# Attention row sums: the diagonal block goes to TensorE by itself instead of into the accumulator

**Profiler page.** How to read it: one execution, slowest core, us unless ns; L and a number is a source line. 1 busy time by engine, 2 the same in 40 slices (tenths; PEclk the granted TensorE clock), 3 DMA queues, 4 the chain that set the end, 5 groups by cost and what they waited for, 6 DMA issues and landing times. The chain is left out here.

```text
span 1780.2 us, 26933 instructions
## 1 busy us (share of the span) xinstructions
PE 1497.2 (84%) x8683; PEld 1033.6 (58%) x8683; DVE 1202.7 (68%) x2724; ACT 797.4 (45%) x1384; POOL 1331.4 (75%) x1133
## 2 busy tenths in 40 slices
PE   4899999999999999999999998899976646543993
PEld 2455556666556766556766566788853313323993
DVE  6866766656766566766666631666569998994874
ACT  2245445345444335534344444434466766532431
POOL 5488988788988788988788876364668565866774
PEclk8699999999999999999999999999988878675997
DMA  6353433333331311312211203023466555543335
GB/s 176 68 97 71 93 72 72 84 72 84 72 84 42 79 37 37 72 37 54 66 36 43 66 13 73 16 60 97 113 164 165 126 142 122 133 124 100 88 103 157
DMA packets 130898, 151.74 MB, mean 85 GB/s; under 512 B 15827, under 2 KB 88927, under 8 KB 130760
## 3 DMA queue, kind: packets, MB, share of 16 engines
q1 hardware_dynamic: 123592, 135.40, 32.2%
q0 software_dynamic: 7168, 14.62, 2.8%
HBM read 65.56 MB, written 34.21 MB: 56 GB/s over the span
## 5 line engine op out<-in xcount | busy, mean ns | idle before, releaser
L843 DVE CUSTOM_DVE_ANT_0 ring<-ring,mask 128x128 f32<-128x128 f32 (+7 forms) x512 | 383.9, 769 | 187.1 <-PE ring L705 186.7
L929 ACT ACTIVATE prob<-ring 128x512 f32<-128x512 f32 x576 | 315.1, 597 | 298.9 <-PE ring L720 295.8
L983 POOL TENSOR_TENSOR acc<-acc,prob 128x512 f32<-128x512 f32 x272 | 353.2, 1298 | 73.2 <-ACT prob L929 49.5
L736 PE MATMUL ps_o<-prob,v 128*64 128x256 f32 x2304 | 282.3, 387 | 4.2 <-issue 3.8
L705 PE MATMUL ring<-k,x 128*128 128x512 f32 (+3 forms) x768 | 252.1, 408 | 36.4 <-ACT prob L929 21.9
L719 PE MATMUL ring<-x,k 128*128 128x512 f32 x576 | 258.0, 448 | 24.5 <-DVE neg_m L843 15.3
L720 PE MATMUL ring<-x,k 128*128 128x512 f32 x576 | 228.6, 397 | 0.0
L705 PEld LDWEIGHTS ring<-k,x 128*128 128x128 f32 x768 | 137.3, 198 | 145.5 <-ACT prob L929 51.4
L736 PEld LDWEIGHTS ps_o<-prob,v 128*64 128x64 f32 x2304 | 154.5, 137 | 106.6 <-issue 38.7
L3019 POOL TENSOR_TENSOR hc<-st,m_crep 128x1024 f32<-128x1024 f32 x64 | 149.5, 2338 | 79.8 <-DVE st L2705 69.8
L980 POOL TENSOR_TENSOR acc<-prob 128x512 f32<-128x512 f32 x144 | 184.8, 1283 | 7.8 <-ACT prob L929 6.4
(11 more groups left out here) (421 smaller groups left out, 2868.8 us busy)
## 6 DMA issues: line engine op xcount, KB each, us to landing
x<-other SPq DMA_DIRECT2D x256, 128.0 KB, 2.4
x_rep<-u_mem SPq DMA_DIRECT2D x64, 512.0 KB, 4.8
x<-rot SPq DMA_DIRECT2D x128, 128.0 KB, 2.4
sorted_in<-zeros SPq DMA_DIRECT2D x3, 1548.0 KB, 11.5
e_sorted<-sorted_in SPq DMA_DIRECT2D x18, 258.0 KB, 3.8
sorted_out<-e_hid SPq DMA_DIRECT2D x18, 256.0 KB, 2.4
slots_in<-zeros SPq DMA_DIRECT2D x2, 2192.0 KB, 14.9
c_rows<-slots_in SPq DMA_DIRECT2D x16, 274.0 KB, 3.1
```

Source lines behind the costliest of these rows:

```text
L736: mm = e.matmul(ps_o[s * D:(s + 1) * D, qb % 2 * 2 * P:(qb % 2 + 1) * 2 * P], v[g % 2][:, kb, :], prob[i % NPROB][:, s * 2 * P:(s + 1) * 2 ...
L843: e.tensor_tensor_reduce(ps, ps, mask_1[:, SEQ - n:SEQ], 1.0, -3.0 * NEG, ALU.add, ALU.min, neg_m[g % 2][:, c, h, qb % QPC:qb % QPC + 1]). ...
L929: e.activation(prob[i % NPROB][:, :], banks(("s2",) + key, BANK), ACT.Exp, scale=-1.0).then_inc(s2_exp.sem, 1)
L983: e.tensor_tensor(total[:, :], total[:, :], tile[:, :], ALU.add).then_inc(summed.sem, 1)
```

**Timings so far.**

- median time, us (3 executions): 1778.82 (1778.34 to 1778.95)
- profiled execution: its time and its span, us: 1781.95 and 1780.2
- PE (TensorE) busy, us: 1497.2 (84%)
- POOL (GpSimd) busy, us: 1331.4 (75%)
- DVE (VectorE) busy, us: 1202.7 (68%)
- ACT (ScalarE) busy, us: 797.4 (45%)
- DMA, mean: 85 GB/s
- mean granted TensorE clock: 0.918

**Reference program.**

```python
qg = q.reshape(b, HKV, G, s, D)                       # b=4, HKV=4, G=4, s=1024, D=64
scores = jnp.einsum('bkgqd,bkpd->bkgqp', qg, k) * scale
causal = jnp.tril(jnp.ones((s, s), dtype=bool))
scores = jnp.where(causal, scores, jnp.float32(-1e+30))
probs = jax.nn.softmax(scores, axis=-1)
out = jnp.einsum('bkgqp,bkpd->bkgqd', probs, v).reshape(b, H, s, D)
```

**Change tried.** The runs are cut once more: the diagonal unit of a query block becomes a run of its own, which GpSimd does not add and TensorE multiplies by ones straight from `prob`. The wait of a run of one unit is on the mask for a diagonal unit and on the exponential for another one, as (1, 0) now is.

```diff
@@ runs()
     for batch in BATCHES:
         for qb in dict.fromkeys(qb for qb, _ in batch):
-            out.append([unit for unit in batch if unit[0] == qb])
+            run = [unit for unit in batch if unit[0] == qb]
+            last = len(run) - (run[-1][0] == run[-1][1])
+            out += [part for part in (run[:last], run[last:]) if part]
     return out
@@ run_ready()
             unit = RUNS[n][-1]
             if len(RUNS[n]) > 1:
                 return summed.sem, summed.at[(g,) + unit]
+            if unit[0] != unit[1]:
+                return s2_exp.sem, s2_exp.at[(g,) + unit]
             return causal.sem, causal.at[(g,) + unit]
```

**Predicted.** The prediction took TensorE to bound the attention, with almost no room. It summed 1778.8 us + 56 for added row sums - 12 for idle time given back, about 1823, and predicted 1822 us, between 1801 and 1839.

**Outcome.** New time over old: 1.0918, so slower.

The changed kernel takes 1942.91 us (median of 4 executions, 1938.42 to 1944.7) against 1778.58 us for the kernel before: ratio 1.0918, 95% interval 1.0893 to 1.0942. It is 164 us slower, and the forecast of 1801 to 1839 us was too low.

The account below looks back on a forecast made before the run.

Parts of the forecast that it names:

- lighter GpSimd: In the attention, 112 fewer additions, 145 us less GpSimd work, free probability buffers sooner: some 12 us of TensorE idle time back.
- added matmuls: In the attention, 112 row sums of four matmuls added on TensorE, about 0.5 us each: 56 us, within 55 to 68.
- That TensorE sets the pace: In the attention, 84 to 1095 us, TensorE is the limit: busy 94.34 of 100 us in a typical stretch, GpSimd 89.32.
- That nothing is waited for anew: Left unstated for the attention: the sum 1778.8 + 56 - 12 has no term for a new wait.
- The masking of the diagonal also comes sooner, but it holds up nothing that counts now: In the attention, earlier masks of diagonal units were given no size in the sum.
- those for `neg_m`: TensorE's 15.3 us idle behind `neg_m` on VectorE, which the change does not touch: little of it expected back.
- the way to the other side: GpSimd is the hidden limit; most of 49 us idle before score matmuls goes, order packs 12 us better: about 1773 us.
- faster: The whole kernel gets faster by over 0.2%: chance 0.09.
- no change: The whole kernel's time stays within 0.2%: chance 0.04.

**Why the prediction was wrong.**

**The main cause.** Of the 164 us, about 98 come from the reuse of one accumulator tile and about 66 from one swap in the order of the steps: on GpSimd, the mask of the last diagonal unit, (7,7), fell behind a rotation. Neither is the work that the change moves. The changed kernel with its two `acc` tiles alternating again took 1844.9 us; with the rotations also shifted in the plan by 0.001, so that GpSimd masks unit (7,7) ahead of a rotation as before, 1781.8 us; with the whole order of before, 1776.9 us, a little less than the kernel before (ratio 0.9978, 0.9968 to 0.9988). In four terms, each the difference of two measured ratios times 1779 us, the loss is: lighter GpSimd -33, added matmuls +29, order +70, tile +98, together +164 us. They add up by the way they are taken, one step after the other; what tests them is a fifth kernel, with the order of before and the tiles as in the changed one. It took 1863.3 us, which gives +87 for the tile and +80 for the order.

**That TensorE sets the pace** was right, and it is why both new waits cost time. In the attention TensorE was busy for 954.8 of 1015 us before; after, for 1029.4 of 1173 us (stretches, before and then after):

```profile
82.00:1097.00 1015.00, 954.77 (x5644) 625.67 (x5644) 628.27 (x1476) 454.89 (x863) 861.11 (x737) 0.99 0.29 62
```

```profile
82.00:1255.00 1173.00, 1029.37 (x6089) 675.02 (x6083) 624.38 (x1474) 450.78 (x861) 715.23 (x624) 0.96 0.25 53
```

**That nothing is waited for anew** is the step that failed. The sum held work added and work removed, had no term for a new wait, and took for granted that the tile that a run gets and the place that a step has stay as they were. Both hang on counts that the change moved. (1) The tile is the run's number, over all runs, modulo two. With a diagonal run after nearly each accumulated one, five accumulated runs in each of 16 groups got the tile of the one just before; GpSimd waited for a row sum exactly 80 times, 303.5 us in all, and through ScalarE this reached TensorE as 49.7 us of idle time before a projection, in 14 places, that were not there before. About two thirds of GpSimd's 303.5 us thus cost nothing. The tile's 98 us are this idle time, some 17 us of other idle time (TensorE idle 143.6 us against 76.5 us with the tiles alternating) and some 25 us of longer busy time (1029.4 against 1004.5 us), where the mean granted clock was 0.96 against 0.98; the two profiled executions lie 92 us apart. The same reuse of a tile alone, put into the kernel before, made it 109 us slower, though with six such runs in a group instead of five. (2) The plan divides a group's time by a total of weights, to which each added sum contributes. That moved the mask of unit (7,7) from just before a rotation to just behind it on GpSimd; with the tiles alternating TensorE waited for it 44.5 us in 14 groups, and with that one swap undone 0.3 us.

**"The masking of the diagonal also comes sooner, but it holds up nothing that counts now"** was wrong in both halves: the mask of unit (7,7) came later, and then TensorE had 46 us of waits behind it.

**The added matmuls, 56 us** (55 to 68), were priced too high: in the order of before, with and without them, the ratios are 0.9978 and 0.9816, so 29 us (22 to 35 by the ends of the intervals). Each row sum added 0.41 us of busy time instead of 0.5 us, 46 us in all, as two row sums in a row begin 0.44 us apart where one alone is 0.60 us long; and 15 us of that went into idle time that was there without them. I charged busy time to the span one to one, on an engine that still had 60 us idle there.

**The lighter GpSimd, 12 us,** was priced too low. With the diagonal units in no row sum at all the kernel took 1744.4 us, 33 us less. TensorE's idle time fell by 20 us (60.2 to 39.9 us): its waits for exponentials from 30.9 to 17.7 us, those for `neg_m`, of which little was expected, from 15.3 to 11.2 us, and those for an accumulated run from 2.9 us to nothing. Its busy time fell by 16 us, for the same number of matmul records, with the granted clock at 1.00 instead of 0.99.

These two misses went the same way: the work alone comes to -4 us, where I had +44. So without the two new waits the prediction, 1822 us, would have been some 45 us too high, and the 1776.9 us measured then lie by the way to the other side, 1773 us, in which the lighter GpSimd pays for the added matmuls. For the work alone, the chances given to "faster" and "no change", 0.09 and 0.04, were too small. That the kernel came out slower, as was forecast with 0.87, was luck: the reason given for it, the added matmuls, does not make it slower.

**The clock.** I did not reckon with it. In one place, after TensorE had stood still for 3.08 us, its granted clock in the next 4 us was 0.60 and 0.54, near the lower of its two levels (1.2 against 2.4 GHz), and a row sum of four records took 1.07 us instead of 0.60 us. With the swap and without it the same matmuls took 1004.5 and 982.0 us of busy time, at a mean granted clock of 0.98 and 1.00, so I put 22.5 us of the swap's 66 us down to the clock. The Trainium skill, in "TensorE: Matmul & The Clock Gate", section "What's actually happening", says that a clock gate sets the rate by how busy the engine has been, with nothing but the full and the half rate between which it switches; the stretches here agree with it, since 0.54 and 0.60 are what stretches mostly at the half rate would show as their mean.

**What to carry to other kernels.**

Where a buffer's number or a step's place comes from a count or a weight, list it before and after a change: whatever adds an entry to the list also renumbers all that is behind it. Count buffers only over those who use them. A wait that is short in the trace and falls 80 times for 5 uses in each of 16 groups names its cause by that number, so compare counts of waits with counts in the plan. And when such side effects are found, put them back one at a time before the change itself is judged; here the change, 9% slower as written, was 0.2% faster with the tiles and the order put back.

**What the runs showed of the hardware.**

A wait of TensorE could cost more than its length: the 14 waits for the mask, all but one 3.1 us long, were 44.5 us of idle time and cost 66 us in all, about half as much again. Behind twelve of them the granted clock of the next 4 us was 0.50 to 0.67; behind the other two, no shorter, it stayed at 1.00. In the kernel whose TensorE was most idle, the changed one, the mean granted clock of the attention was 0.96 and the mean of one row sum record 400 ns; in the one least idle it was 1.00 and 379 ns.
